# A decoder layer with sparse attention and eight experts: gelus in two bursts of four per tile

## What was changed

Gelus, down products and the gating before them come for four experts at a time, in two segments of a tile instead of four. The up products keep their pairs; their results lie in four places, two in psPU and two in psC, and the gated rows and gelu results have four buffers. The up products of experts 0 to 3 both come in segment 7. `hid_g`, the gated result, keeps two buffers. The room in SBUF comes from a smaller scratch area for DMA.

```diff
@@ -189,10 +189,10 @@
         gates_sum = sb("gates_sum", [P, 2, NE])
         gate_t = sb("gate_t", [NE, P])
         gate_b = sb("gate_b", [P, NE, P])
-        x_in = sb("x_in", [P, 2, NC, P])
-        hid_all = sb("hid_all", [P, 4, NC, P])
-        hid = [hid_all[:, k, :, :] for k in range(2)]
-        hid_g = [hid_all[:, 2 + k, :, :] for k in range(2)]
+        x_in = sb("x_in", [P, 4, NC, P])
+        hid_all = sb("hid_all", [P, 6, NC, P])
+        hid = [hid_all[:, k, :, :] for k in range(4)]
+        hid_g = [hid_all[:, 4 + k, :, :] for k in range(2)]
         fin = sb("fin", [P, D])
 
         gate_tz = sb("gate_tz", [NE, FIRST])
@@ -210,7 +210,7 @@
         w_qkv = S_all[:, :, :].rearrange("p k n -> p (k n)")[:, 0:NC * 3 * D].rearrange("p (c n) -> p c n", c=NC)
         flat_S = S_all[:, :, :].rearrange("p k n -> p (k n)")
         raw = [flat_S[:, NC * 3 * D:(NC + 1) * 3 * D], x_all[:, :, :].rearrange("p k n -> p (k n)")]
-        flat_hid = hid_all[:, :, :, :].rearrange("p e c n -> p (e c n)").rearrange("p (j c n) -> p j c n", j=2, c=NC)
+        flat_hid = hid_all[:, 0:4, :, :].rearrange("p e c n -> p (e c n)").rearrange("p (j c n) -> p j c n", j=2, c=NC)
         ctx_t, k2_t = flat_hid[:, 0, :, :], flat_hid[:, 1, :, :]
         mag = [p2[:, 0:3 * D], p2_t[:, 0:3 * D]]
         halves = [flat_S[:, (NC + 1) * 3 * D:][:, j * 3 * D // 2:(j + 1) * 3 * D // 2] for j in range(4)]
@@ -230,10 +230,10 @@
         psF = psSF[:, 512:512 + D]
         psP = psPU[:, 0:512]
         gates_z = psC[:, 0:TWICE * FIRST].rearrange("p (e n) -> p e n", e=TWICE)
-        up_z = psC[:, 512:512 + TWICE * NC * FIRST].rearrange("p (e c n) -> p e c n", e=TWICE, c=NC)
+        up_z = psC[:, 256:256 + TWICE * NC * FIRST].rearrange("p (e c n) -> p e c n", e=TWICE, c=NC)
         values_ps = [(psB if b < 2 else psPU[:, 512:1024])[:, b % 2 * D:(b % 2 + 1) * D] for b in range(B)]
         sum_z = psS[0:NE, 0:2]
-        up_ps = [psPU[:, 512 + j * D:512 + (j + 1) * D] for j in range(2)]
+        up_ps = [ps[:, 512 + j * D:512 + (j + 1) * D] for ps in (psPU, psC) for j in range(2)]
         turn = psB[:, 0:D].rearrange("p (c n) -> p c n", c=NC)
         y_ps = psB[:, D:2 * D]
         qkv_ps = [psC, psSF]
@@ -489,20 +489,20 @@
                 xt = x2_t0 if isinstance(c, int) and c == 0 else x2_t
                 pool.wait_ge(f_bc, val(2 * f + 2))
                 for e in range(lo, hi):
-                    wait(pool, f_h, NE * f + e - 1)
-                    nc.gpsimd.tensor_tensor(x_in[:, e % 2, :, :], xt[:, :, :],
+                    wait(pool, f_h, NE * f + e - 3)
+                    nc.gpsimd.tensor_tensor(x_in[:, e % 4, :, :], xt[:, :, :],
                                             gate_b[:, e, :].unsqueeze(1).to_broadcast([P, NC, P]),
                                             ALU.mult).then_inc(f_xin, 1)
 
             def gated(f, lo):
-                for e in range(lo, lo + 2):
+                for e in range(lo, lo + 4):
                     pool.wait_ge(f_gelu, val(2 * (NE * f + e) + 2))
                     wait(pool, f_y, NE * f + e - 1)
-                    nc.gpsimd.tensor_tensor(hid_g[e % 2][:, :, :], hid[e % 2][:, :, :],
+                    nc.gpsimd.tensor_tensor(hid_g[e % 2][:, :, :], hid[e % 4][:, :, :],
                                             gate_b[:, e, :].unsqueeze(1).to_broadcast([P, NC, P]),
                                             ALU.mult).then_inc(f_hg, 1)
                     if isinstance(f, int) and f == 0 and e >= TWICE:
-                        nc.gpsimd.tensor_tensor(hid_gz[:, e, :, :], hid[e % 2][:, :, 0:FIRST],
+                        nc.gpsimd.tensor_tensor(hid_gz[:, e, :, :], hid[e % 4][:, :, 0:FIRST],
                                                 gate_b[:, e, 0:FIRST].unsqueeze(1).to_broadcast([P, NC, FIRST]),
                                                 ALU.mult).then_inc(z_kept, 1)
 
@@ -526,10 +526,10 @@
                     2: [(0.5, lambda: root(g1_ln, rs1, c, 0)), (4.5, lambda: add_bias(c))],
                     5: [(0.5, lambda: root(g4_ln, rs4, c, 0))],
                     6: [(8.8, lambda: experts_in(f, c, 0, 2))],
-                    8: [(0.7, lambda: gated(f, 0)), (0.8, lambda: experts_in(f, c, 2, 4))],
-                    9: [(0.7, lambda: gated(f, 2)), (0.8, lambda: experts_in(f, c, 4, 6))],
-                    10: [(0.7, lambda: gated(f, 4)), (0.8, lambda: experts_in(f, c, 6, NE))],
-                    11: [(0.7, lambda: gated(f, 6))],
+                    7: [(0.8, lambda: experts_in(f, c, 2, 4))],
+                    8: [(0.8, lambda: experts_in(f, c, 4, 6))],
+                    9: [(0.7, lambda: experts_in(f, c, 6, NE)), (0.8, lambda: gated(f, 0))],
+                    11: [(0.7, lambda: gated(f, 4))],
                     12: [(0.5, lambda: root(f_ln, rs7, f, 1))],
                 }.get(i, [])
 
@@ -689,11 +689,11 @@
                                          ).then_inc(f_bc, 1)
 
             def gelus(f, lo):
-                for e in range(lo, lo + 2):
-                    act.wait_ge(f_h, val(NE * f + lo + 2))
-                    wait(act, f_hg, NE * f + e - 1)
+                for e in range(lo, lo + 4):
+                    act.wait_ge(f_h, val(NE * f + e // 2 * 2 + 2))
+                    wait(act, f_hg, NE * f + e - 3)
                     for g in range(NC):
-                        nc.scalar.activation(hid[e % 2][:, g, :], up_ps[e % 2][:, g * P:(g + 1) * P],
+                        nc.scalar.activation(hid[e % 4][:, g, :], up_ps[e % 4][:, g * P:(g + 1) * P],
                                              ACT.Gelu, bias=b_1[:, e, g:g + 1]).then_inc(f_gelu, 1)
 
             def attention(kind, b, qt, p):
@@ -724,10 +724,8 @@
                     6: [(1.5, lambda: out_of(g5_dve, ROUTE * c + 3, l_exp[:, :], logit[:, :], g5_exp, ACT.Exp)),
                         (8.7, lambda: out_of(f_turn, f + 1, gate_t[:, :], psB[0:NE, 0:P], f_t)),
                         (8.9, lambda: gates_out(f))],
-                    7: [(6, lambda: gelus(f, 0))],
-                    8: [(6, lambda: gelus(f, 2))],
-                    9: [(6, lambda: gelus(f, 4))],
-                    10: [(6, lambda: gelus(f, 6))],
+                    8: [(4.3, lambda: gelus(f, 0))],
+                    10: [(4.3, lambda: gelus(f, 4))],
                 }.get(i, [])
 
             act.wait_ge(ld_exp, val(16 * 4))
@@ -848,6 +846,7 @@
             def scores2(c, b):
                 pe.wait_ge(g2_qt, val(NC * c + 2))
                 wait(pe, f_bc, 2 * c)
+                wait(pe, f_gelu, 2 * NE * c)
                 for g in range(NC):
                     mm = nc.tensor.matmul(psC[:, g * 512:(g + 1) * 512], q2_t[:, g, :],
                                           k2_bd[:, ds(b, 1), g, :, :].rearrange("p b h n -> p (b h n)"),
@@ -883,13 +882,13 @@
                         mm.then_inc(f_b, 1)
 
             def up(f, lo):
-                wait(pe, f_gelu, 2 * (NE * f + lo))
+                wait(pe, f_gelu, 2 * (NE * f + lo - 2))
                 for e in range(lo, lo + 2):
                     pe.wait_ge(f_xin, val(NE * f + e + 1))
                     for g in range(NC):
                         for c in range(NC):
-                            mm = nc.tensor.matmul(up_ps[e % 2][:, g * P:(g + 1) * P],
-                                                  w_1[:, e, c, g * P:(g + 1) * P], x_in[:, e % 2, c, :],
+                            mm = nc.tensor.matmul(up_ps[e % 4][:, g * P:(g + 1) * P],
+                                                  w_1[:, e, c, g * P:(g + 1) * P], x_in[:, e % 4, c, :],
                                                   start=(c == 0), stop=(c == NC - 1))
                     mm.then_inc(f_h, 1)
 
@@ -926,11 +925,10 @@
                     5: [(3.5, lambda: turned(g4_ln, LN * c + 4, x2_0 if zero else x2, g5_turn)),
                         (4.5, lambda: by_rows(g5_t, c + 1, x2_t0 if zero else x2_t, w_r, g5_l, y_ps[:, 0:NE]))],
                     6: [(8.6, lambda: turn_gates(f, c)), (8.8, lambda: spread_gates(f))],
-                    7: [(5.5, lambda: up(f, 0))],
-                    8: [(5.5, lambda: up(f, 2)), (5.6, lambda: down(f, 0))],
-                    9: [(5.5, lambda: up(f, 4)), (5.6, lambda: down(f, 2))],
-                    10: [(5.5, lambda: up(f, 6)), (5.6, lambda: down(f, 4))],
-                    11: [(5.6, lambda: down(f, 6))],
+                    7: [(5.5, lambda: up(f, 0)), (5.6, lambda: up(f, 2))],
+                    8: [(5.5, lambda: up(f, 4))],
+                    9: [(5.5, lambda: up(f, 6)), (5.6, lambda: down(f, 0))],
+                    11: [(5.6, lambda: down(f, 4))],
                 }.get(i, [])
 
             def last():
@@ -1420,7 +1418,7 @@
     arrays["b_2"] = i["L0_ffn_b2"]
     arrays = {k: np.ascontiguousarray(v) for k, v in arrays.items()}
 
-    nc = bacc.Bacc("TRN2", target_bir_lowering=False, num_devices=1)
+    nc = bacc.Bacc("TRN2", target_bir_lowering=False, num_devices=1, dynamic_dma_scratch_size=2048)
```

## The computation

```python
def attn(x):                      # 16 heads of 16
    q, k, v = (keep_2_largest_of_each_head(x @ w.T) for w in (wq, wk, wv))
    s = causal(q @ k.T / 4)
    s = top_64_of_each_row(s)     # the rest is -inf
    return (softmax(s) @ v) @ wo.T

def xattn(x, ctx):                # 16 heads of 16, ctx has 64 rows per sequence
    ...
    return softmax((x @ wq.T + bq) @ (ctx @ wk.T + bk).T / 4) @ (ctx @ wv.T + bv) @ wo.T + bo

def ffn(x):                       # 8 experts, hidden 256, 2 chosen per row
    probs = softmax(x @ router_w + router_b)
    mask = the two largest, made to sum to 1     # (2048, 8)
    mask[top_i, [0, 1]] += top_p                 # adds to rows 0 to 7 only
    mask = minimum(mask, 320)
    h = gelu(einsum("ned,edh->neh", mask[:, :, None] * x[:, None, :], w1) + b1)
    return einsum("ne,ned->nd", mask, einsum("neh,ehd->ned", h, w2) + b2)

x = layernorm(x + attn(x)); x = layernorm(x + xattn(x, ctx)); x = layernorm(x + ffn(x))
```

## Baseline

| | |
|---|---|
| profiled execution, its own time | 1975.38 us |
| its span in the trace | 1973.6 us |
| VectorE (DVE) busy | 1652.7 us, 84% |
| TensorE (PE) busy | 1282.5 us, 65% |
| ScalarE (ACT) busy | 1071.0 us, 54% |
| GpSimd (POOL) busy | 693.5 us, 35% |
| chain that ended last | DVE 48%, issue 21%, PE 16%, ACT 5%, POOL 4%, DVEq 4% |

### Profiler output for the unedited kernel

One profiled execution on the slowest core, in us unless ns is written; L12 is line 12 of the kernel. 1 busy time (PEld: TensorE's weight loads), 2 busy tenths in 40 slices (PEclk: granted clock), 3 DMA queues, 4 the chain that ended last, 5 costly groups with the idle time before them and its releaser, 6 DMA issues.

```text
span 1973.6 us, 30665 instructions
## 1 busy us (share of the span) xinstructions
PE 1282.5 (65%) x5707; PEld 969.8 (49%) x5707; DVE 1652.7 (84%) x4996; ACT 1071.0 (54%) x2618; POOL 693.5 (35%) x1076
## 2 busy tenths in 40 slices
PE   4444346786756777876547687767466878665486
PEld 2222224564545565644436465545355656444365
DVE  5989689889998878889898879999888798999911
ACT  1111245777645586767436566676456667665221
POOL 3434323443324254433214344332233434331232
PEclk7666556686856686768657677777567778666577
DMA  5000000000000000000000000000000000000000
GB/s 176 11 11 16 0 1 4 1 6 1 1 6 1 6 1 7 6 1 1 8 1 2 6 7 1 7 1 1 7 1 6 2 7 1 6 1 3 1 3 3
DMA packets 19051, 16.57 MB, mean 8 GB/s; under 512 B 3209, under 2 KB 18458, under 8 KB 18850
## 3 DMA queue, kind: packets, MB, share of 16 engines
q1 hardware_dynamic: 10992, 8.01, 1.3%
q10 hardware_dynamic: 7858, 6.46, 1.1%
HBM read 12.36 MB, written 2.11 MB: 7 GB/s over the span
## 4 chain that ended last, share of the span: by engine, by line
DVE 48%; issue 21%; PE 16%; ACT 5%; POOL 4%; DVEq 4%; ACTq 1%; POOLq 0%; DMA 0%; SPq 0%; another core or an unknown queue 0%
DVE eight L1160 7%; DVE count L1124 6%; DVE count L1175 5%; DVE count L1191 4%; PE psPU L891 3%; PE psSF L802 3%; DVE neg_m L1081 2%; DVE hit L1164 2%; DVE wanted L1131 2%; DVEq L1151 2%; PE psSF L903 2%; DVE r_neg L1077 2%; PE psPU L813 1%; DVE mark L1119 1%; POOL v_s L436 1%
## 5 line engine op out<-in xcount | busy, mean ns | idle before, releaser
L466 POOL TENSOR_TENSOR prob<-S_all,keep 128x128 f32<-128x128 f32 (+3 forms) x256 | 217.5, 869 | 742.5 <-DVE keep L1138 702.6
L802 PE MATMUL psSF<-k_t,q_h 128*128 (+4 forms) x512 | 281.1, 656 | 117.2 <-ACT S_all L611 64.4
L813 PE MATMUL psPU<-ident,prob 128*128 128x128 f32 x640 | 160.2, 380 | 256.0 <-POOL prob L466 241.6
L813 PEld LDWEIGHTS psPU<-ident,prob 128*128 128x128 f32 x640 | 100.0, 194 | 343.9 <-issue 216.4
L638 ACT ACTIVATE over<-S_all,thresh 128x128 bf16<-128x128 f32 (+3 forms) x256 | 141.8, 561 | 147.3 <-DVE thresh L1210 109.6
L823 PEld LDWEIGHTS psO<-v_s,prob_t 128*128 128x128 f32 x1280 | 199.6, 235 | 18.4 <-issue 7.9
L823 PE MATMUL psO<-v_s,prob_t 128*128 (+1 forms) x1280 | 194.1, 291 | 9.2 <-ACT prob_t L666 8.8
L1124 DVE TENSOR_TENSOR_SCAN count<-mark 128x128 f32<-128x128 bf16 (+3 forms) x256 | 197.7, 814 | 0.0
L891 PE MATMUL psPU<-x_in,w 128*128 128x128 f32 x1024 | 185.3, 357 | 15.2 <-POOL x_in L493 15.2
L891 PEld LDWEIGHTS psPU<-x_in,w 128*128 128x128 f32 x1024 | 183.0, 274 | 23.9 <-POOL x_in L493 11.3
L802 PEld LDWEIGHTS psSF<-k_t,q_h 128*128 128x128 f32 x512 | 111.1, 266 | 149.6 <-issue 139.3
(11 more groups left out here) (185 smaller groups left out, 2981.8 us busy)
## 6 DMA issues: line engine op xcount, KB each, us to landing
w<-in_w ACTq DMA_DIRECT2D x2, 2048.0 KB
prob_t<-in_x_t SPq DMA_DIRECT2D x16, 128.0 KB, 2.2
x_rows<-in_x SPq DMA_DIRECT2D x16, 128.0 KB, 2.0
out<-fin SPq DMA_DIRECT2D x16, 128.0 KB
S_all<-in_w_qkv SPq DMA_DIRECT2D x1, 768.0 KB, 5.7
gate_b<-in_ctx_t ACTq DMA_DIRECT2D x4, 128.0 KB
head_rows<-in_head_rows SPq DMA_DIRECT2D x1, 512.0 KB
w_o<-in_w_o ACTq DMA_DIRECT2D x2, 256.0 KB, 3.4
```

The source lines that it names most:

```text
L466: nc.gpsimd.tensor_tensor(prob[k][:, 0:W], S[(2 * p + k) % 8][:, 0:W], keep[k][:, 0:W], ALU.mult).then_inc(prob_ready, 1)
L802: nc.tensor.matmul(out, q_h[h % 4][:, :], k_t[:, h // 8, ds(b * T, W)], start=True, stop=False)
L813: mm = nc.tensor.transpose(psP[:, col + j * P:col + (j + 1) * P], prob[k][:, j * P:(j + 1) * P], ident[:, :])
```

## Timing with the edit

Change in run time: +1.2%.

The changed kernel takes 1996.34 us, the median of four runs (1991.05 to 2000.2), against 1973.14 us (1968.13 to 1977.64): a ratio of 1.0116, interval 1.008 to 1.0153. 15 us less was forecast, and 23 us more were measured. Beside the earlier trace rows of before stand these groups by line of the changed kernel, in the same columns, and then the line of its page with the busy time of each engine.

The account below looks back on a forecast made before the run. It took VectorE as the limit in most slots, and a chain through ScalarE and TensorE where rows are two blocks wide; 22 + 6 - 13 = 15 us less gave 1957 us, range 1928 to 1986.

Parts of the forecast that it names:

- a gain of 28 us: Less work on the path: 22 us in four tiles two blocks wide, 6 us in the other twelve at 0.5 us each.
- a loss of 13 us: GpSimd's third gating waits for TensorE's first down product, delaying the flag for VectorE's selection: 0.8 us per tile, 13 us.
- The prediction's own strongest case for slower: Blocked GpSimd at 2.5 us per tile in all 16 tiles: 40 us against 28 gained, 1984 us; slower 0.21.
- loads and waits would leave ScalarE: On ScalarE, about 50 table loads, 64 us, go, and most of the idle 52.7 + 28.2 us before gelus.
- the tiles two blocks wide gain: Half of four loads per tile and 3 us of up products leave the path: 5.6 us, four tiles, 22 us.

## Review

### Why the prediction was wrong

It forecast 1957 us, 15 us less than before, from a gain of 28 us (fewer table loads on the path) and a loss of 13 us (GpSimd blocked with two buffers). The kernel takes 1996.34 us, 23 us more than before.

**The main cause is the late flag.** GpSimd gates four experts in a row into two buffers, so that the third waits for TensorE's first down product. Behind it in GpSimd's order stands the flag, one integer that GpSimd makes and without which VectorE can't begin its next selection. In one place its input was ready at 1236.05 us and GpSimd took it up at 1245.50 us. The trace of the changed kernel has 61.1 us of VectorE's idle time ended by that flag, up to 8.6 us at once. With nothing changed but the order on GpSimd, the flag ahead of the third gating, the kernel took 1960.35 us, 36 us less (34 by the ratios to the kernel before, 0.9945 and 1.0116), though GpSimd still waited 138.2 us for down products instead of 168.8 us. With four gated buffers it took 1957.08 us, 39 us less.

**The step that failed is the size of this term.** The prediction named the wait, and put it at 0.8 us per tile, 13 us; the two runs price it at 34 to 39 us, 2.1 to 2.5 us per tile. The 0.8 us was the distance in one slot of the kernel before, in a tile one block wide, between the start of a down product and VectorE's next start. In that very slot of the changed kernel VectorE stood 4.71 us. It had finished its last piece at 1070.82 us; the first down product began 0.85 us later, which alone is as long as the whole term. Then came what the term left out: 1.21 us until that product let GpSimd go, 1.55 us of two gatings, and 1.11 us from the start of the flag to VectorE's next start. Wider tiles stood longer, for the one wait that each of the last 12 tiles has: 4.0 to 4.7 us at one block, 5.5 to 5.9 at two, 6.3 to 8.6 at three, and 1.0 at four. By the time between one head pair's selection and the next, the step with this wait in it grew by 8.9 us for three tiles of one block, 16.8 us at two and 19.0 us at three, and shrank by 4.8 us at four. So the width of the tile that was read made the estimate lower, but even for that width it was too small, 0.8 us against 3.0. The prediction's own strongest case for slower, 2.5 us per tile and 40 us in all, was the right size of the loss; its total of 1984 us was still 12 us too low, for the other term.

**The gain was a third to three fifths of what was counted.** It was put at 28 us. With the late flag taken away, the kernel is 12.3 us under the kernel before on the same chip with four buffers (16.5 us by its ratio, 0.9916) and 9 us with the flag moved (10.8 us by its ratio, 0.9945). That loads and waits would leave ScalarE was right: 56 loads are gone (50 were counted), and it is 72.8 us less busy. That the tiles two blocks wide gain was right in direction: with four buffers three of them are 5.2 us faster in all, and with the flag moved 8.0 us, where 5.6 us each had been counted. With four buffers three tiles three blocks wide gain 7.9 us, those of one and four blocks 0.5 and 1.6 us. What was not counted is that work comes back in another slot (a tile is worked in eight slots, one after another). With four buffers the step from slot 3 to 4 is 10.1 us longer over these 12 tiles; there the first burst of four gelus stands ahead of the signs, the pass of ScalarE over the scores that VectorE counts, and the next up products wait for it. The step from slot 4 to 5 is 16.5 us shorter. TensorE waits 51.6 us for gelus before up products, where it had no such wait, and VectorE's wait for the signs went from 14.5 to 27.6 us. How the missing gain divides between these two waits was not isolated.

**The place of the bursts is no second cause of the loss.** With only the flag moved, and the bursts where the change put them, the kernel is faster than before. With four buffers and the bursts put behind the signs, it took 1997.64 us instead of 1957.08 us: the cross attention's scores then wait 76.3 us for the last gelus to free the PSUM that they now share, and the up products 84.9 us instead of 51.6. Loads do cost time where the bursts now stand: with 64 loads and 32 short exponentials put inside them, the kernel with four buffers took 2012.28 us, 55.2 us more. What the 56 removed loads alone had cost at their old places no run shows.

A page of the Trainium skill, "ScalarE: Activation LUTs", section "What ACT_TABLE_LOAD costs", gives about 1283 ns for the load and some 1380 ns of drain, 2.66 us for a switch. The first figure is this trace's own, 1283 ns in every group. The drain does not show here:

```profile
1253.85 0.38 ACT L676 ACTIVATE x_t<-psB 128x256 f32<-128x256 f32 x1 [2.35 <-PE psB L829]
1254.25 1.28 ACT L696 ACT_TABLE_LOAD   x1
1255.55 1.15 ACT L696 ACTIVATE hid_all<-psPU,b 128x128 f32<-128x128 f32 x4
```

In the changed kernel an activation ends at 1254.23 us, the load starts at 1254.25 us and the first gelu at 1255.55 us, so the switch takes 1.32 us. The measurement decides, and 56 loads are 72 us and not twice that.

### What to carry to other kernels

When an engine that runs in order is given a longer batch, compare the batch with its buffers first: the first item that must wait for another engine holds back everything behind it, also a 0.3 us flag for an engine that has nothing to do with the batch. Put what the bottleneck engine waits for ahead of any wait that the batch can bring; here that was worth 34 to 36 us and took no memory. Size such a wait link by link, from the moment at which the bottleneck engine is out of work to its next start: the product that frees the buffer, the items of the batch still to come, the flag and its reading. Do it for every width of the loop, and not for one: here it came to 4.71 us where only the first link, 0.8 us, had been counted.

### What was not expected of the hardware

The price of a load of the function table goes by its place, not by its 1283 ns: loads put inside a burst ahead of the signs cost the kernel 0.86 us each (64 loads with 32 short exponentials, 55.2 us), while taking 56 away, with the waits that the rearrangement brought, gave 12.3 us with four buffers (16.5 us by the ratio), 0.2 to 0.3 us each. And GpSimd, busy 35% of the time, could wait 138.2 us for down products at a price of about 3 us, not clear of noise, once nothing urgent stood behind the wait, where 168.8 us of waiting with the flag behind it cost 39 us.
